# The subtraction for the low halves of the queries moves one unit later on VectorE, behind that unit's maxima (decoder block, one core)

## Chip, cores, metric

One NeuronCore of a Trainium2 chip runs the whole program. The metric is the device time in microseconds (us) of one execution, from the first instruction to the last. The four compute engines are TensorE (PE, its weight loads PEld), VectorE (DVE), ScalarE (ACT) and GpSimd (POOL). Each works through its own list of instructions in order and waits on semaphores; SyncE (SP) issues most of the DMAs.

## The reference

`x` has shape (2, 1024, 256), float32, 2048 tokens in all. Three blocks follow one another, each with a residual sum and a layer norm without scale:

```
x = layernorm(x + attn(x))             # a linear state-space mixer: u = x W_in + b_in, h = h A + u Bm,
                                       # y = (h C' + u D') * sigmoid(x W_gate + b_gate), y W_out + b_out
x = layernorm(x + xattn(x, ctx, ctx))  # cross attention, 16 heads of 16, 64 keys a batch row:
                                       # Q = x Wq + bq, softmax(Q K' / 4) V, then Wo
x = layernorm(x + ffn(x))              # router, softmax, each of 8 experts takes its top 256 tokens,
                                       # silu up and down products, weighted scatter-add
```

The change lies in the second block. The product of queries and keys has to be near float32, so the queries Q are split into a rounded high half `QH` and the rest `QL = Q - QH`.

## The kernel before

**Tiles and units.** The tokens form 16 tiles of 128 rows, four tiles to a block (n = 0 to 3). From the mixer's output product to the router's logits, the middle of the kernel is one software pipeline: `for g in UNITS` (g = -5 to 31) stands in the program of each engine, and every stage handles the tile `t = g - LAG[stage]`. The lags are z1 -5 (mixer output, first residual and norm), mx 2 (products for the row maxima), nmt 6 (transposed maxima, by blocks), sc 7 (scores), pv 11 (weighted values), att 12, z2 13, x2t 14 and lg 15. So unit 5 holds tile 10 of z1, tile 3 of mx, and so on. I name a unit by its g and write q(n, c) for half c of the query product of block n, QH(n, c) and QL(n, c) for its two halves.

**The queries.** TensorE computes q(n, 0) in unit 4n and q(n, 1) in unit 4n + 1 (`queries`, line 1411, product at L1415), both near the end of the unit, behind the products for the maxima (`high_scores`, L1427). Both go to the same PSUM bank, number 1 (`Q_BANK = 1`, line 363). Before a product may start a bank, `turn` (line 1204) waits until the bank's previous contents are taken:

```
k, u = turn_of[name]
if u:
    pe.wait_ge(moved[k], u)
```

ScalarE rounds the bank plus the bias into QH (L1066, unit 4n + c) and signals `q_hi`. VectorE then subtracts, `QL = (bank + bias) - QH` (L1999), and this instruction signals `moved` for the bank, so it is what gives bank 1 back. SyncE waits for both halves of a block (lines 633 and 634) and then issues twelve DMAs that lay QH, QH and QL into `QS` (L643), the operand of the scores (L1451) from unit 4n + 7. In units 14 and later bank 1 is used by other products; x2t(0) in unit 14 is the first, and it waits for QL(3, 1).

**The order on VectorE in a unit.** The residual sum of z1 (L1876), in units 1 and 5 the gating of a later block (`gated`, two multiplications at L1864, which wait for products of TensorE at L1383), the two maxima of tile g - 2 (L1893, live in units 2 to 17) with the statistics of z1 between and behind them (L1881, L1886), the rounding of the maxima into a high and a low part (L1906, L1911), the inverse sums and the attention values (L1954, L1961, from unit 11), then the QL of this unit, then from unit 12 `ATL` (L2005) and from unit 13 the second residual and norm. The maxima go to TensorE to be transposed (L1435), ScalarE copies them to `QS` (L1054 to L1057). The first norm of a tile goes on to GpSimd (L807 to L812) and to ScalarE (L978); four tiles of it are transposed (L1408), copied (L1034) and make the operand of q of the next block.

Of the kernel before, what the change touches and what calls it, by code (L numbers as in the profile page):

```python
# [17 lines left out]
def decoder_block(  # L18
# [3 lines left out]
    F32, F32R, BF16 = mybir.dt.float32, mybir.dt.float32r, mybir.dt.bfloat16  # L22
# [3 lines left out]
    ALU, ACT, AX = mybir.AluOpType, mybir.ActivationFunctionType, mybir.AxisListType  # L26
# [3 lines left out]
    KC = D // P  # L30
# [39 lines left out]
    SECOND_LATER = 2  # L70
    SECOND_LAST = 4
    CENTRE_UNIT = -4
    RAW_UNIT = NT + LAG["sc"]
    UNITS = range(LAG["z1"], NT + LAG["lg"] + 1)
    LEVELS = [1 << k for k in range(7)]
# [3 lines left out]
    with es:  # L79
# [9 lines left out]
        def place(name, shape, dt, at=None):  # L89
            size = 2 if dt in (BF16, F16, I16) else 4  # L90
            for s in shape[1:]:
                size *= s
            size = -(-size // 32) * 32
            if at is None:
                at = top[0]
                top[0] += size
            assert at + size <= 229344, (name, at + size)
            t = nc.alloc_sbuf_tensor_at(name, shape, dt, offset=at)
            offset_of[name] = at
            end_of[name] = at + size  # L100
            return t
# [45 lines left out]
        bq_c = place("bq_c", [P, KC], F32)  # L147
# [22 lines left out]
        QH = place("QH", [P, 2, KC, BLK], F32R, offset_of["XH"])  # L170
        QL = place("QL", [P, 2, KC, BLK], F32R, offset_of["XL"])
# [133 lines left out]
        def sem(name):  # L305
            return es.enter_context(nc.semaphore(name))
# [5 lines left out]
        def live(g, stage):  # L312

            return 0 <= g - LAG[stage] < NT
# [6 lines left out]
        def block_of(g, stage):  # L321

            t = g - LAG.get(stage, 0)
            return t // TPB if 0 <= t < NT and t % TPB == 0 else None
# [13 lines left out]
        def product(name, k):  # L338
            turn_of[name] = (k, uses[k])
            uses[k] += 1  # L340
# [55 lines left out]
        for g in UNITS:  # L396
            n = block_of(g, "x1t")
# [3 lines left out]
            if live(g, "z1"):  # L401
                product(("z1", g - LAG["z1"]), 6 + g % 2)
            if g == CENTRE_UNIT:
                product("wrm", 0)
# [68 lines left out]
        def bank_of(name):  # L473
            return bank[turn_of[name][0]]

        def wait_filled(eng, name):

            k, u = turn_of[name]
            eng.wait_ge(filled[k], u + 1)
# [14 lines left out]
        def queries_over(eng):  # L494
            wait_filled(eng, ("mx", NT - 1, KC - 1))
            eng.wait_ge(bo_added, NB)
            for r in range(2):
                eng.wait_ge(qs_in[r], 16 * 3 * 4 * (NB // 2))
# [8 lines left out]
        def sem_moved(name):  # L507
            return moved[turn_of[name][0]]
# [26 lines left out]
        q_hi, qs_in = sem("q_hi"), [sem("qs_in0"), sem("qs_in1")]  # L535
# [180 lines left out]
        def _(pool):  # L716
# [104 lines left out]
            for g in UNITS:  # L821
# [3 lines left out]
                if n is not None:  # L825
                    if n == 0:
# [4 lines left out]
                        .then_inc(bo_added, 1)  # L831
                if g == RAW_UNIT:
                    queries_over(pool)
# [367 lines left out]
        def _(pe):  # L1201
# [200 lines left out]
            def transposed(n):  # L1402

                pe.wait_ge(ln1_out, TPB * (n + 1))
                for c in range(KC):
                    o = turn(("x1t", n, c))
                    for s in range(TPB):
                        last = pe.transpose(o[:, s * P:(s + 1) * P], X[:, TPB * n + s, c * P:(c + 1) * P], ident[:])  # L1408
                    last.then_inc(filled[c], 1)
# [80 lines left out]
            def router_sums():  # L1490
                pe.wait_ge(bias2_in, 16 * (6 + NG))
                pe.wait_ge(pool_consts, 1)
                o = turn("wrm")
                for c in range(KC):
                    last = pe.matmul(o[:, 0:32], ones_f[:], wr_s[:, c, :], start=(c == 0), stop=(c == KC - 1))
                last.then_inc(sem_filled("wrm"), 1)
# [18 lines left out]
            for g in UNITS:  # L1515
                if live(g, "z1"):
                    mixer_out(g - LAG["z1"])
                if block_of(g, "x1t") is not None:
                    transposed(block_of(g, "x1t"))
                if g == CENTRE_UNIT:  # L1520
                    router_sums()
# [197 lines left out]
        def _(dve):  # L1719
# [150 lines left out]
            def add(which, t, name):  # L1870

                if t % TPB == 0:
                    dve.wait_ge(xb_added if which == 1 else bo_added, t // TPB + 1)
                wait_filled(dve, name)
                r = X[:, t, 0:D]
                dve.tensor_tensor(r, bank_of(name)[:, 0:D], r, ALU.add).then_inc(sem_moved(name), 1)  # L1876
# [37 lines left out]
            def biased(n):  # L1914
                if n == 0:
                    dve.wait_ge(bias2_in, 16 * (6 + NG))
                wait_filled(dve, ("lgt", n))
                got = bank_of(("lgt", n))[:, 0:P].rearrange("p (s e) -> p s e", s=TPB)[:, :, 0:E]
                k = norm_at[2, TPB * n]
                assert [norm_at[2, TPB * n + s] for s in range(TPB)] == list(range(k, k + TPB))  # L1920
                to = lgt[:, TPB * n:TPB * n + TPB, :]
                dve.wait_ge(ln_pool, k + TPB)
                link(dve.tensor_tensor(to, got, rstd[:, k:k + TPB].unsqueeze(2).to_broadcast([P, TPB, E]), ALU.mult))
                dve.tensor_tensor(to, to, br_all[:].unsqueeze(1).to_broadcast([P, TPB, E]), ALU.add)\
                    .then_inc(sem_moved(("lgt", n)), 1)

            def centred():
                wait_filled(dve, "wrm")
                dve.scalar_tensor_tensor(wr_s[:], bank_of("wrm")[:, 0:32].unsqueeze(1).to_broadcast([P, KC, 32]), -1.0 / D,
                                         wr_s[:], ALU.mult, ALU.add).then_inc(sem_moved("wrm"), 1)  # L1930
# [34 lines left out]
            for g in UNITS:  # L1965
                z1, mx, pv, z2 = [g - LAG[k] for k in ("z1", "mx", "pv", "z2")]
                if live(g, "z1"):
                    add(1, z1, ("z1", z1))
                if g == CENTRE_UNIT:
                    centred()  # L1970
                for n in (2, 3):
                    if g == Y_UNIT[n]:
                        gated(n)
                if live(g - 1, "z2") and z2 - 1 < LATE:
                    mean_variance(2, z2 - 1)
                if live(g, "mx"):
                    maxima(mx, 0)
                if live(g, "z1"):
                    statistics(1, z1, ("z1", z1))
                if live(g, "mx"):  # L1980
                    maxima(mx, 1)
                if live(g, "z1"):
                    mean_variance(1, z1)
                n = batch_of(g, 1)
                if n is not None and n < NB - 2:
                    biased(n)
                if live(g, "mx"):
                    maxima_high(mx)
                if live(g, "pv"):
                    inverse_sums(pv)  # L1990
                if live(g, "mx"):
                    maxima_low(mx)
                if live(g, "pv"):
                    attended(pv)
                for c in range(KC):
                    n = block_of(g - c, "q")
                    if n is not None:
                        dve.wait_ge(q_hi, KC * n + c + 1)
                        dve.scalar_tensor_tensor(QL[:, n % 2, c], bank_of(("q", n, c))[:], bq_c[:, c:c + 1],  # L1999
                                                 QH[:, n % 2, c].bitcast(F32), ALU.add, ALU.subtract)\  # L2000
                            .then_inc(sem_moved(("q", n, c)), 1)
                if live(g, "att"):
                    t = g - LAG["att"]
                    dve.wait_ge(ath_made, t + 1)
                    dve.tensor_tensor(ATL[:, t % 2].rearrange("p c k -> p (c k)"), bank_of(("att", t))[:, 0:D],  # L2005
                                      ATH[:, t % 2].rearrange("p c k -> p (c k)").bitcast(F32), ALU.subtract)\
                        .then_inc(sem_moved(("att", t)), 1)
                if live(g, "z2"):
                    add(2, z2, ("z2", z2))
                    statistics(2, z2, ("z2", z2))  # L2010
                    if z2 >= LATE:
                        mean_variance(2, z2)
                n = batch_of(g, 1)
                if n is not None and n >= NB - 2:
                    biased(n)
                for part in TABLES_AT.get(g, ()):
                    masks(part)
                if z2 == NT - 1:
                    largest(0)
                if z2 == NT:  # L2020
                    probabilities(0)
# [164 lines left out]
            for step in expert_steps:  # L2186
# [14 lines left out]
                if step[0] == "up":  # L2201
# [6 lines left out]
                    if step[2] == 2 and e % GS == 0 and e // GS + 1 < NG:  # L2208
                        g = e // GS + 1
# [89 lines left out]
```

## Time and profile before

| what | value |
|---|---|
| median of three runs | 301.17 us (296.86, 304.80, 301.17) |
| span of the profiled execution, first to last instruction | 301.2 us |
| time of the profiled execution around its span | none listed; the span stands for it |
| PE busy | 249.7 us (83%) |
| DVE busy | 193.8 us (64%) |
| ACT busy | 159.7 us (53%) |
| POOL busy | 137.8 us (46%) |
| stretch with the eight QL, from the first to the last | 58.8 to 111.1 us |

A line of the timeline gives start, length, engine, line, operation with output and inputs, and in brackets how long the engine stood idle before it and what released it. Long TensorE products are pipelined, so the length of one line reaches beyond the start of the next.

### The profile page before, as it was taken

How to read it: one execution, taken by the hardware profiler on the slowest of the kernel's cores; microseconds unless marked ns; L12 is line 12 of the kernel's file. 1: busy time of each engine (PE TensorE's matmuls, PEld its weight loads, DVE VectorE, ACT ScalarE, POOL GpSimd, SP SyncE). 2: the span in 40 equal slices, each digit the busy share in tenths (PEclk: the TensorE clock that was granted, in tenths of full speed). 3: DMA queues.
4: the chain of work that ended last, by engine and by line, in shares of the span. 5: the costliest groups of instructions: out<-in, count | busy, mean ns of one | idle time of the engine just before them, and what ended most of it. 6: DMA issues, size and time to landing. Idle time of an engine off the chain costs nothing.

```text
span 301.2 us, 5168 instructions
## 1 busy us (share of the span) xinstructions
PE 249.7 (83%) x1689; PEld 205.1 (68%) x1689; DVE 193.8 (64%) x594; ACT 159.7 (53%) x336; POOL 137.8 (46%) x205
## 2 busy tenths in 40 slices
PE   8999999899988999999997111376599999999990
PEld 4756458575556879989895111336599999999890
DVE  1743357368957478848777788751267866776495
ACT  3654512525587356565324677212357987875454
POOL 6813955626253301555567976077453144443000
PEclk9999999999999799999999555557599999999998
DMA  6960013036192817469000399223226745522665
GB/s 185 291 139 16 1 31 77 0 70 139 32 209 64 181 42 150 114 164 307 4 1 1 111 394 291 86 73 108 71 55 160 204 71 113 125 33 26 159 218 209
DMA packets 33403, 35.59 MB, mean 118 GB/s; under 512 B 10338, under 2 KB 25698, under 8 KB 33122
## 3 DMA queue, kind: packets, MB, share of 16 engines
q1 hardware_dynamic: 29858, 30.90, 36.5%
q0 software_dynamic: 2784, 4.00, 7.8%
q10 hardware_dynamic: 736, 0.38, 0.4%
q8 instruction: 14, 0.23, 0.3%
q14 instruction: 11, 0.09, 0.1%
HBM read 18.16 MB, written 8.19 MB: 87 GB/s over the span
## 4 chain that ended last, share of the span: by engine, by line
PE 58%; DVE 16%; ACT 10%; issue 5%; DMA 4%; POOL 2%; another core or an unknown queue 2%; SPq 1%; DVEq 0%; POOLq 0%; ACTq 0%
PE bank L1218 13%; PE bank L1464 9%; PE bank L1675 6%; PE bank L1415 4%; DVE junk L2042 3%; PE bank L1307 3%; PE bank L1383 2%; PE bank L1451 2%; DMA Y<-summed_rows 2%; PE bank L1398 2%; ACT bank L1135 2%; PE bank L1427 1%; PE bank L1228 1%; DMA summed_rows<-OUT,idx 1%
## 5 line engine op out<-in xcount | busy, mean ns | idle before, releaser
L881 POOL DMA_INDIRECT summed_rows<-OUT,idx x14 | 21.8, 1556 | 37.8 <-DVE OUT L2160 35.7
L807 POOL TENSOR_SCALAR var_eps<-mean_var 128x1 f32<-128x1 f32 x32 | 7.3, 227 | 59.4 <-DVE mean_var L1886 59.0
L1464 PEld LDWEIGHTS bank<-VB,PT 128*128 128x128 f32 x256 | 33.0, 194 | 1.6
L1464 PE MATMUL bank<-VB,PT 128*128 128x34 f32 x256 | 31.4, 270 | 0.0
L1135 ACT ACTIVATE bank<-bank,b_up_c 128x256 f32<-128x256 f32 (+1 forms) x48 | 19.5, 447 | 18.1 <-PE bank L1218 13.0
L1218 PE MATMUL bank<-FTH,WUH 128*128 128x256 f32 x94 | 28.4, 302 | 0.0
L1218 PE MATMUL bank<-FTL,WUH 128*128 128x256 f32 x94 | 27.6, 293 | 0.0
L1218 PE MATMUL bank<-FTH,WUL 128*128 128x256 f32 x94 | 27.6, 293 | 0.0
L1893 DVE TENSOR_REDUCE NMF<-bank 128x8 f32<-128x512 f32 x32 | 21.7, 681 | 8.1 <-PE bank L1427 8.0
L1675 PE MATMUL bank<-WDH,MH 128*128 128x256 f32 x80 | 23.2, 290 | 1.2 <-DVE ML L2174 1.2
L871 POOL DMA_INDIRECT XG<-routed_rows,idx x16 | 15.5, 971 | 18.1 <-DVE idx L2136 13.8
L1675 PE MATMUL bank<-WDH,ML 128*128 128x256 f32 x80 | 22.6, 282 | 0.0
L1675 PE MATMUL bank<-WDL,MH 128*128 128x256 f32 x80 | 22.6, 282 | 0.0
L992 ACT ACTIVATE PT<-bank 128x512 f32<-128x512 f32 x32 | 18.6, 596 | 5.8 <-PE bank L1451 5.7
L2170 DVE TENSOR_TENSOR ML<-bank,MH 128x512 fp32r<-128x512 f32 x16 | 11.0, 688 | 14.9 <-ACT MH L1141 14.9
L818 POOL TENSOR_SCALAR X<-X,mean_var,rstd 128x256 f32<-128x256 f32 x16 | 19.7, 1234 | 1.4
L808 POOL TENSOR_TENSOR rstd<-var_eps,neg_half 128x1 f32<-128x1 f32 x32 | 18.2, 570 | 2.7
L1218 PEld LDWEIGHTS bank<-FTL,WUH 128*128 128x128 f32 x94 | 19.4, 206 | 0.0
L1218 PEld LDWEIGHTS bank<-FTH,WUH 128*128 128x128 f32 x94 | 19.2, 204 | 0.0
L1218 PEld LDWEIGHTS bank<-FTH,WUL 128*128 128x128 f32 x94 | 18.9, 201 | 0.0
L1451 PE MATMUL bank<-QS,KS 128*128 128x512 f32 x32 | 15.5, 485 | 2.9 <-ACT QS L1054 1.3
L1415 PE MATMUL bank<-X,WQ 128*128 128x512 f32 x32 | 15.6, 608 | 1.5 <-ACT X L1034 1.5
(350 smaller groups left out, 743.4 us busy)
## 6 DMA issues: line engine op xcount, KB each, us to landing
WDR<-in_L_ffn_W_down SPq DMA_DIRECT2D x8, 640.0 KB
QS<-QH SPq DMA_DIRECT2D x32, 128.0 KB, 3.0
WUR<-in_L_ffn_W_up SPq DMA_DIRECT2D x4, 682.0 KB, 4.8
routed_rows<-X SPq DMA_DIRECT2D x2, 1056.0 KB, 10.0
X<-in_x SPq DMA_DIRECT2D x4, 512.0 KB, 5.1
QS<-QL SPq DMA_DIRECT2D x16, 128.0 KB, 3.0
summed_rows<-X SPq DMA_DIRECT2D x2, 1024.0 KB, 6.0
Y<-summed_rows SPq DMA_DIRECT2D x8, 256.0 KB, 5.5
```

The lines of the kernel that those rows point to most:

```text
L808: pool.tensor_tensor(rstd[:, at], var_eps[:, at], neg_half[:, 0:width], ALU.pow).then_inc(ln_pool, 1)
L818: pool.tensor_scalar(X[:, t, 0:D], X[:, t, 0:D], mean_var[:, k, 0:1], rstd[:, k:k + 1], ALU.subtract, ALU.mult).then_inc(ln2_out, 1)
L871: pool.indirect_dma_start(XG[:, s, :], None, routed, bass.IndirectOffsetOnAxis(ap=idx[:, s:s + 1].bitcast(U32), axis=0)).then_inc(gathered ...
L881: pool.indirect_dma_start(summed, bass.IndirectOffsetOnAxis(ap=idx[:, 2 * e + h:2 * e + h + 1].bitcast(U32), axis=0), OUT[:, (2 * e + h) % ...
L992: act.activation(PT[m % 2][:, j, :], bank_of(("sc", m, j))[:], ACT.Exp, scale=SCALE)\
L1135: last = act.activation(mid[0:w, i], mid[0:w, i], ACT.Silu, bias=b_up_c[0:w, g, f:f + 1])
L1218: last = pe.matmul(o, a, b, start=(n == 0), stop=(n == 3 * len(pairs) - 1))
L1415: last = pe.matmul(o[:, :], WQ[:, k, c * P:(c + 1) * P], X1[n][:, k], start=(k == 0), stop=(k == KC - 1))
L1451: pe.matmul(o[:, :], KS[:, j, m // 2, :], QS[:, r, j, :], start=True, stop=True)\
L1464: last = pe.matmul(o[:, j * 34:(j + 1) * 34], PT[m % 2][:, j, s * P:(s + 1) * P], VB[:, m // 2, j].rearrange("p h d -> p (h d)"), start=Tr ...
L1675: pe.matmul(o[:, 0:D], a[:, e % 4, f, cols], b[:, e % 3, f], start=(f == 0 and k == 0), stop=False)
L1893: dve.tensor_reduce(NMF[:, t % 2, c * half:(c + 1) * half], bank_of(name)[:].rearrange("p (h k) -> p h k", k=SE), AX.X, ALU.max, negate=Tr ...
```

## The change

The eight instructions QL(n, c) leave the end of unit 4n + c and stand in unit 4n + c + 1, behind the two maxima and the statistics of that unit and ahead of the rounding of the maxima. Their wait on `q_hi` and their signal stay as they are. ScalarE's rounding to QH, TensorE's order, SyncE's list and the numbering of the banks' uses are as before. The lines that follow line 73 of the old file have a number one higher in the new one, and QL has L1992 there.

```diff
@@ -70,6 +70,7 @@
     SECOND_LATER = 2
     SECOND_LAST = 4
     CENTRE_UNIT = -4
+    QL_LATER = 1
     RAW_UNIT = NT + LAG["sc"]
     UNITS = range(LAG["z1"], NT + LAG["lg"] + 1)
     LEVELS = [1 << k for k in range(7)]
@@ -1984,6 +1985,13 @@
                 n = batch_of(g, 1)
                 if n is not None and n < NB - 2:
                     biased(n)
+                for c in range(KC):
+                    n = block_of(g - c - QL_LATER, "q")
+                    if n is not None:
+                        dve.wait_ge(q_hi, KC * n + c + 1)
+                        dve.scalar_tensor_tensor(QL[:, n % 2, c], bank_of(("q", n, c))[:], bq_c[:, c:c + 1],
+                                                 QH[:, n % 2, c].bitcast(F32), ALU.add, ALU.subtract)\
+                            .then_inc(sem_moved(("q", n, c)), 1)
                 if live(g, "mx"):
                     maxima_high(mx)
                 if live(g, "pv"):
@@ -1992,13 +2000,6 @@
                     maxima_low(mx)
                 if live(g, "pv"):
                     attended(pv)
-                for c in range(KC):
-                    n = block_of(g - c, "q")
-                    if n is not None:
-                        dve.wait_ge(q_hi, KC * n + c + 1)
-                        dve.scalar_tensor_tensor(QL[:, n % 2, c], bank_of(("q", n, c))[:], bq_c[:, c:c + 1],
-                                                 QH[:, n % 2, c].bitcast(F32), ALU.add, ALU.subtract)\
-                            .then_inc(sem_moved(("q", n, c)), 1)
                 if live(g, "att"):
                     t = g - LAG["att"]
                     dve.wait_ge(ath_made, t + 1)
```

VectorE's list in units 0 and 1 of the kernel before (`filled` is TensorE's signal that a bank is full, `moved` that it is taken; the first row ends the statistics of unit 0):

```order
L1886 BN_AGGR mean_var<-bn_97 128x2 [waits ln_stats]
L1999 SCALAR_TENSOR_TENSOR QL<-bank,bq_c,QH 128x512 [waits q_hi]
L1876 TENSOR_TENSOR X<-bank,X 128x256 [waits filled7]
L1864 TENSOR_TENSOR G<-bank,G 128x512 [waits moved2,filled4]
L1864 TENSOR_TENSOR G<-bank,G 128x512 [waits moved3,filled5]
L1881 BN_STATS bn_97<-X 128x6 [waits moved7]
L1886 BN_AGGR mean_var<-bn_97 128x2 [waits ln_stats]
L1999 SCALAR_TENSOR_TENSOR QL<-bank,bq_c,QH 128x512 [waits q_hi]
```

and of the changed one, from the same place, two rows into unit 2:

```order
L1887 BN_AGGR mean_var<-bn_97 128x2 [waits ln_stats]
L1877 TENSOR_TENSOR X<-bank,X 128x256 [waits filled7]
L1865 TENSOR_TENSOR G<-bank,G 128x512 [waits moved2,filled4]
L1865 TENSOR_TENSOR G<-bank,G 128x512 [waits moved3,filled5]
L1882 BN_STATS bn_97<-X 128x6 [waits moved7]
L1887 BN_AGGR mean_var<-bn_97 128x2 [waits ln_stats]
L1992 SCALAR_TENSOR_TENSOR QL<-bank,bq_c,QH 128x512 [waits q_hi]
L1877 TENSOR_TENSOR X<-bank,X 128x256 [waits filled6]
```

QL(0, 0) moved behind the residual sum, both gatings and the statistics of unit 1. QL(0, 1) left the end of unit 1 and comes behind the maxima of unit 2.

VectorE's list in unit 5 of the kernel before, from QL(1, 0) at the end of unit 4 to QL(1, 1) and the residual sum of unit 6:

```order
L1999 SCALAR_TENSOR_TENSOR QL<-bank,bq_c,QH 128x512 [waits q_hi]
L1876 TENSOR_TENSOR X<-bank,X 128x256 [waits filled7]
L1864 TENSOR_TENSOR G<-bank,G 128x512 [waits moved4,filled4]
L1864 TENSOR_TENSOR G<-bank,G 128x512 [waits moved5,filled5]
L1893 TENSOR_REDUCE NMF<-bank 128x8 [waits filled2]
L1881 BN_STATS bn_97<-X 128x6 [waits moved7]
L1893 TENSOR_REDUCE NMF<-bank 128x8 [waits filled3]
L1886 BN_AGGR mean_var<-bn_97 128x2 [waits ln_stats]
L1906 CAST NMS<-NMF 128x8x2 [waits moved3,moved2]
L1911 TENSOR_TENSOR NMS<-NMF,NMS 128x8x2 [waits nm_hi]
L1999 SCALAR_TENSOR_TENSOR QL<-bank,bq_c,QH 128x512 [waits q_hi]
L1876 TENSOR_TENSOR X<-bank,X 128x256 [waits filled6]
```

and of the changed one:

```order
L1877 TENSOR_TENSOR X<-bank,X 128x256 [waits filled7]
L1865 TENSOR_TENSOR G<-bank,G 128x512 [waits moved4,filled4]
L1865 TENSOR_TENSOR G<-bank,G 128x512 [waits moved5,filled5]
L1894 TENSOR_REDUCE NMF<-bank 128x8 [waits filled2]
L1882 BN_STATS bn_97<-X 128x6 [waits moved7]
L1894 TENSOR_REDUCE NMF<-bank 128x8 [waits filled3]
L1887 BN_AGGR mean_var<-bn_97 128x2 [waits ln_stats]
L1992 SCALAR_TENSOR_TENSOR QL<-bank,bq_c,QH 128x512 [waits q_hi]
L1907 CAST NMS<-NMF 128x8x2 [waits moved3,moved2]
L1912 TENSOR_TENSOR NMS<-NMF,NMS 128x8x2 [waits nm_hi]
L1877 TENSOR_TENSOR X<-bank,X 128x256 [waits filled6]
```

QL(1, 0) now stands behind seven instructions of unit 5, and no QL stands between the maxima of unit 5 and the residual sum of unit 6. Units 9 and 13 have the same pattern, without the gatings.

## Rows read from the trace of the kernel before

**Rows 1.** The cores: span in us and mean granted TensorE clock.

```profile
core 0: 301.2 us, clock 0.912
```

**Rows 2.** Tile QL: what VectorE waited for, who waited for it (us, times), landing.

```profile
  ACT QH L1066: 11.0, 8
...
  PEld bank L1415: 0.2, 1
...
DMA to landing us min/median/max: 2.3/3.0/3.6
```

**Rows 3.** The chain that ended last, in order of time: start, us on it.

```profile
60.59 1.72 PE bank L1415 x4
...
77.89 0.75 DVE QL L1999
...
88.71 0.75 DVE QL L1999
...
110.37 0.31 DVE QL L1999
```

**Rows 4.** Timeline, unit 1, PE and DVE.

```profile
60.42 1.88 PE L1415 MATMUL bank<-X,WQ 128*128 128x512 f32 x4
60.63 0.69 DVE L1864 TENSOR_TENSOR G<-bank,G 128x512 f32<-128x512 f32 x1 [0.17 <-PE bank L1383]
...
61.69 0.18 DVE L1886 BATCH_NORM_AGGREGATE mean_var<-bn 128x2 f32<-128x6 f32 x1
```

**Rows 5.** Timeline, units 5 and 6, PE and DVE.

```profile
74.98 0.69 DVE L1864 TENSOR_TENSOR G<-bank,G 128x512 f32<-128x512 f32 x1 [0.17 <-PE bank L1383]
75.24 1.88 PE L1415 MATMUL bank<-X,WQ 128*128 128x512 f32 x4
...
76.96 1.03 PE L1398 MATMUL bank<-WOUT,G 128*128 128x256 f32 x4
...
77.29 0.18 DVE L1906 CAST NMS<-NMF 128x16 fp32r<-128x16 f32 x1
...
78.55 0.41 DVE L1876 TENSOR_TENSOR X<-bank,X 128x256 f32<-128x256 f32 x1
```

**Rows 6.** Timeline, units 9 and 10, PE, DVE and ACT.

```profile
88.89 0.40 PE L1427 MATMUL bank<-KM,QH 128*128 128x512 f32 x1
...
89.58 1.92 PE L1415 MATMUL bank<-X,WQ 128*128 128x512 f32 x4
89.71 0.68 DVE L1893 TENSOR_REDUCE NMF<-bank 128x8 f32<-128x512 f32 x1
...
91.42 0.18 DVE L1906 CAST NMS<-NMF 128x16 fp32r<-128x16 f32 x1
91.54 0.69 ACT L1066 ACTIVATE QH<-bank,bq_c 128x512 fp32r<-128x512 f32 x1 [1.37 <-PE bank L1415]
...
92.77 0.60 ACT L978 ACTIVATE X<-X,shift,rstd 128x256 f32<-128x256 f32 x1 [0.55 <-POOL shift L812]
```

**Rows 7.** Timeline, units 13 and 14, PE and ACT.

```profile
106.61 0.39 PE L1427 MATMUL bank<-KM,QH 128*128 128x512 f32 x1
...
107.65 1.96 PE L1415 MATMUL bank<-X,WQ 128*128 128x512 f32 x4
...
110.23 0.38 ACT L1073 ACTIVATE ATH<-bank 128x256 fp32r<-128x256 f32 x1
...
111.60 0.60 PE L1435 MATMUL bank<-ident,NMS 128*32 128x128 f32 x4 [0.59 <-DVE ATL L2005]
```

**Rows 8.** Windows: stretch, its us, busy time by engine, granted clock, DMA.

```profile
92.00:96.00 4.00, 3.01 (x20) 2.28 (x18) 3.59 (x9) 3.35 (x7) 1.43 (x4) 1.00 0.00 0
97.70:101.20 3.50, 3.50 (x17) 3.31 (x17) 1.50 (x6) 1.87 (x4) 1.19 (x1) 0.51 0.94 195
```

**Rows 9.** Timeline: the last copy of block 1, and its first scores.

```profile
89.20 0.60 SPq L643 DMA_DIRECT2D QS<-QL  x1
...
94.72 0.47 PE L1451 MATMUL bank<-QS,KS 128*128 128x512 f32 x1 [0.99 <-ACT QS L1054]
```

## The prediction, made before the changed kernel ran

> **What bounds the kernel now.** I read the span first, then the tile QL, then the chain that ended last, and then the timelines of PE, DVE and ACT through units 0 to 15, one beside the other, and the windows for the clock last. The span is 301.2 us [rows 1]. The tile view shows what the change is aimed at. Before its eight instructions VectorE stood idle for 11.0 us in all, waiting for ScalarE's QH. It also shows who waits for QL: almost nobody, 0.2 us once, on TensorE [rows 2]. So the 11.0 us are idle time of an engine that others seldom wait for. The reader should not take them for a gain. The chain says how much of them is: it passes through QL at three places, for 0.75, 0.75 and 0.31 us, 1.8 us together [rows 3]. Most of the rest of this stretch lies on TensorE, q(0, 1) in unit 1 among it (the piece at 60.59) [rows 3]. What delays TensorE there delays the end.
>
> **What the change does to a wait.** q(n, 0) and q(n, 1) share PSUM bank 1, and QL(n, 0) is what gives it back. Before, QL(n, 0) stood at the end of unit 4n and was done long before TensorE came to q(n, 1) near the end of unit 4n + 1. Now it stands behind the maxima and statistics of unit 4n + 1. TensorE finishes its inputs for those just before it wants q(n, 1), so in units 1, 5, 9 and 13 it must wait for VectorE to work through them and then for QL. Behind that wait on TensorE are the next tile's z1 and all later products. I work each out on the clock of the old trace, with 0.06 us from the end of QL to the start of the product as an estimate from the small gaps between releaser and released in the rows.
>
> Unit 1. The second gating starts at 60.63, and it had been idle 0.17 us for TensorE, so it starts no earlier without QL ahead of it. The last statistics stand at 61.69 for 0.18, so QL(0, 0) runs from 61.87 to 62.62 and q(0, 1) starts at 62.68 instead of 60.42 [rows 4]. That is +2.25 us on a TensorE that is on the chain, with nothing to hide it.
>
> Unit 5. The second gating again waited for TensorE (0.17 us, 74.98). QL(1, 0) takes the place of the rounding of the maxima at 77.29, ends at 78.04, and q(1, 1) starts at 78.10 instead of 75.24: +2.86 on TensorE. The chain goes on through z1 of tile 11, which TensorE starts at 76.96 + 2.86 = 79.82 and ends 1.03 later, at 80.85. Its residual sum on VectorE stood at 78.55, held there by QL(1, 1), which is now gone from its front [rows 5]. So +2.3 us, the removed QL already taken off. From there GpSimd, ScalarE's norm, its exponentials and the copy for q(2, 0) pass it on.
>
> Unit 9. The first maximum can start when its product ends, 88.89 + 0.40 = 89.29, 0.42 before its 89.71. The rounding behind the maxima then comes at 91.42 - 0.42 = 91.00, QL(2, 0) takes that place and ends at 91.75, q(2, 1) starts at 91.81 instead of 89.58: +2.2. QH(2, 1) on ScalarE starts at 91.54 + 2.2 = 93.74 and ends at 94.43. The norm of tile 14 is behind it on ScalarE, and the chain runs through that norm, then the copies of the maxima and the scores. It stood at 92.77 because of GpSimd's shift, so it moves by about 1.6, not 2.2 [rows 6]. I take +1.6.
>
> Unit 13. The second maximum starts when its product ends, 106.61 + 0.39 = 107.00, takes 0.68 (the size in rows 6), QL(3, 0) ends at 108.43, q(3, 1) starts at 108.5 instead of 107.65: +0.85. Then ATH ends at 110.61 + 0.85 = 111.46, and ATL, which had to stand behind QL(3, 1) until 110.37 + 0.75 = 111.12, now starts at 111.46. TensorE waits for ATL at 111.60 [rows 3, 7]. So +0.35.
>
> The sum is 2.25 + 2.3 + 1.6 + 0.35 = 6.5 us. The wait itself is not in the trace of before, except for those 0.2 us, so its price has bounds: from -1.8 (the three QL leave the chain and TensorE does not wait) to 2.25 + 2.86 + 2.2 + 0.85 = 8.2 (all of each delay reaches the end). I take 6.5, nearest to the rows that follow each delay.
>
> **Edits at no cost.** QL in units 2, 6, 10 and 14 delays the rounding of the maxima and the next residual sum by 0.75 us. No product of TensorE needs these soon, and before the next maxima VectorE mostly waits for TensorE again, which takes the delay up; without that cover it would be 0.75 us for each, 3.0 in all. The copies to QS start when QL(n, 1) is done and the queue is free. For block 1, the tightest, the last copy was issued at 89.20 and its scores started at 94.72, held by ScalarE's copy of the maxima [rows 9]. With the 3.0 us that a copy takes to land [rows 2], 2.5 us are to spare. That queue was held until the maxima's DMA anyway, and by unit 11 the scores themselves move by 1.6 us more than it does. SyncE's later loads stand behind waits that move with the rest. ScalarE and GpSimd have nothing added.
>
> **The clock.** The granted clock of TensorE fell once in this stretch, to 0.51 from 97.70 to 101.20 (the lower of its levels, 1.2 GHz, against 2.4). Before that, in 92 to 96, TensorE had been busy for 3.01 of 4 us [rows 8]. Three of the new waits leave it idle for 2.2 to 2.9 us in one piece, emptier stretches than that one. A fall costs at most half of 3.4 us, 1.7 us, where products are the bound. Behind unit 1 they are, behind units 5 and 9 the chain soon leaves TensorE and I count half. None of the new falls is in the trace: the bounds are 0 and 3 x 1.7 = 5.1. I take one whole and a half one, 1.7 + 0.85 = 2.5 us.
>
> The Trainium skill ("TensorE: Matmul & The Clock Gate", section "What's actually happening") lets a monitor of how busy the array has lately been set this clock. [...] The trace agrees so far as its one fall stands behind 3.01 busy us of 4 [rows 8], but it has no wait of over 2 us in this stretch to show more.
>
> So 301.2 + 6.5 + 2.5 = 310.2 us. The span of the profiled execution and the median of the runs (301.17) are the same number, so nothing is shifted. The three runs spread from 296.86 to 304.80, more than several terms here, and that goes into the range. About 2% (6.0 us) is what a measurement of this kernel can tell from no change, so the border is at 307.2.
>
> **Rivals.**
> First, the waits without a new fall of the clock: 301.2 + 6.5 = 307.7. For it: the one fall of before came behind small gaps, the longest in the rows 0.99 us [rows 9], so gaps alone may not be what brings one. Against it: the new ones are two to three times as long.
> Second, on the other side, the bank is free in time. Then TensorE does not wait for q(n, 1), and QL leaves the chain at its three places: 301.2 - 1.8 = 299.4 us, not slower. It decides at whether QL(n, 0) ends before 60.42, 75.24, 89.58 and 107.65. For it: 11.0 us of idle VectorE are removed [rows 2], so VectorE could run ahead. Against it: in units 1 and 5 its gatings wait for TensorE even so [rows 4, 5], which leaves QL(n, 0) 2 us late.
> Third, all three waits bring a fall that reaches the end whole: 301.2 + 6.5 + 5.1 = 312.8.
> Fourth, the copies to QS become the bound: if a block's twelve copies land behind their scores by as much as the shift of QL(n, 1), one unit of (89.58 - 75.24) / 4 = 3.6 us [rows 5, 6], less the 2.5 to spare [rows 2, 9], it is 1.1 us on top of the forecast, 311.3. Against it: the queue's order, as told above.
> That the change does not do what it says I leave out: the order of VectorE's list shows the move.
>
> **How the numbers follow.** Forecast 0.45, first rival 0.25, second 0.10, third 0.14, fourth 0.06. The range goes from 304.8, below the first rival by about half its waits' uncertainty and the runs' spread, to 313.8, one us above the third. It leaves out the second rival and a little at the top. Faster by over 2% would need much more than the second rival gives: 0.02. Within 2%: the rest of the second rival and half of the first, 0.20. Slower by over 2%: 0.78.
>
> **What would show it.** In the profile of the changed kernel the tile QL should have hardly any idle time before it, and TensorE at L1415 should wait for QL four times: about 2.2, 2.9, 2.2 and 0.9 us. The chain should pass VectorE's gatings, statistics, maxima and QL in units 1, 5 and 9. The granted clock should fall at least once more between 60 and 100. Copies to QS should land before their scores. The forecast is wrong if TensorE waits at q(n, 1) for less than 1 us a time, if those waits are there but the norms and exponentials behind them start no later (slack I have not seen), or if the scores wait for the QS copies.

## The result, and the profile after

The changed kernel takes 304.01 us (median of four runs, 302.74 to 304.74), the kernel before beside it 299.01 us (295.72 to 304.80). The ratio is 1.0271, with a 95% interval from 1.0211 to 1.0330: slower by 2.7%, about 8 us of 296. Two of the four executions of the kernel before (301.17 and 304.80) fell into a slower state that the ratio leaves out, so the difference of the two medians, 5.0 us, says less than the change costs.

The span of the changed kernel's profiled execution is 300.9 us, hardly another than the 301.2 of the kernel before. That pair of spans misleads. In the execution profiled before, VectorE and ScalarE stood still for several microseconds in the expert stage, on something that the profile calls remote and that is no part of the change. The waits of the kernel before, from 200 to 216 us (engine and line, what it waited for, us, times, longest):

```profile
DVE lh L2130 <- remote: 6.4, 1, 6.4
...
ACT bank L1135 <- remote: 3.5, 1, 3.5
```

So I compare the stretch in which the change acts. Its start is the first product of q(0, 0), its end the transposition of the router table (L1562 before, L1563 after), the first product behind the pipeline. I call the time between them the stretch. It was 167.99 - 56.02 = 111.97 us before and is 174.82 - 56.00 = 118.82 after, 6.85 more. A later profile of the kernel before, without the remote wait, has a span of 293.2 us and a stretch of 110.54; against it the changed kernel's span is 7.7 us longer and its stretch 8.28.

The tile QL after: its instructions; what VectorE waited for before them (the list is empty); who waited for them (us, times):

```profile
L1992 DVE SCALAR_TENSOR_TENSOR QL<-bank,bq_c,QH x8: 718/720/743, 61.8 to 121.0; 128x512 fp32r<-128x512 f32 x8
its engine sat idle before it (us, times) until:
who waited for it (us, times):
  PEld bank L1416: 8.9, 4
  PE bank L1416: 7.1, 4
```

This answers to [rows 2]. VectorE's 11.0 us of idle time before QL went to nothing, and 7.1 us of TensorE waiting for QL came in their place, four times. VectorE did not stop waiting either. Its waits after, from 55 to 125 us:

```profile
DVE X L1877 <- PE bank L1399: 16.1, 6, 4.6
DVE NMF L1894 <- PE bank L1428: 4.9, 6, 1.2
```

It waits for TensorE at the residual sum instead.

The four waits of TensorE in its timeline (start, length, in brackets the idle time before and its cause), answering to [rows 4 to 7]:

```profile
62.53 3.05 PE L1416 MATMUL bank<-X,WQ 128*128 128x512 f32 x4 [1.97 <-DVE QL L1992]
...
81.88 1.98 PE L1416 MATMUL bank<-X,WQ 128*128 128x512 f32 x4 [2.57 <-DVE QL L1992]
...
97.94 1.98 PE L1416 MATMUL bank<-X,WQ 128*128 128x512 f32 x4 [1.98 <-DVE QL L1992]
...
114.86 1.99 PE L1416 MATMUL bank<-X,WQ 128*128 128x512 f32 x4 [0.63 <-DVE QL L1992]
```

The first of them shows a second thing in its length: four products took 3.05 us there and 1.98 in the others. The chain that ended last in unit 1 and behind it (start, us, what), where [rows 3] had TensorE alone:

```profile
58.84 1.73 PE bank L1384 x4
60.60 0.69 DVE G L1865
61.29 0.34 DVE bn L1882
61.66 0.18 DVE mean_var L1887
61.84 0.65 DVE QL L1992
62.53 3.05 PE bank L1416 x4
65.58 1.50 PE bank L1399 x4
```

See how the chain leaves TensorE for VectorE's gating and statistics, passes QL and comes back. The granted clock after, in four windows of 4 us (us, busy time of PE, PEld, DVE, ACT, POOL with instructions, clock, DMA share, GB/s):

```profile
60.00:64.00 4.00, 2.03 (x5) 0.82 (x4) 2.28 (x5) 0.00 (x0) 1.06 (x3) 0.91 0.00 0
64.00:68.00 4.00, 4.00 (x11) 2.49 (x11) 0.43 (x1) 1.17 (x2) 0.00 (x0) 0.66 0.00 0
80.00:84.00 4.00, 2.12 (x6) 1.14 (x7) 2.09 (x7) 0.10 (x1) 1.06 (x3) 1.00 0.03 7
96.00:100.00 4.00, 2.06 (x6) 1.08 (x7) 2.15 (x7) 0.43 (x2) 1.97 (x4) 1.00 0.37 84
```

A clock of 1.00 is the upper of its two levels and 0.50 the lower; a number between them mixes the two. It fell once, behind the first wait. Behind the second and third, where TensorE was busy as little, it stayed at its upper level. The fall that the kernel before had near 98 us [rows 8] is not in this execution.

### The profile page after: what moved, and what is told of

The parts are those of the page before. It is cut to its first block, busy times and chain, and to the rows that moved or that the text cites. A ratio compares the mean times of both kernels' runs of the same rounds, so it can differ in the third digit from the quotient of the medians.

```text
span 300.9 us, 5168 instructions
## 1 busy us (share of the span) xinstructions
PE 249.2 (83%) x1689; PEld 202.8 (67%) x1689; DVE 193.2 (64%) x594; ACT 159.2 (53%) x336; POOL 143.9 (48%) x205
## 4 chain that ended last, share of the span: by engine, by line
PE 59%; DVE 19%; ACT 9%; DMA 5%; issue 5%; POOL 2%; DVEq 0%; SPq 0%; POOLq 0%; ACTq 0%
PE bank L1219 13%; PE bank L1465 8%; PE bank L1676 6%; PE bank L1416 6%; DVE junk L2043 3%; PE bank L1308 3%; PE bank L1399 3%; PE bank L1384 2%; PE bank L1452 2%; DMA X<-in_x 2%; DVE NMF L1894 2%; ACT bank L1136 1%; PE bank L1632 1%; DVE bn L1882 1%; DMA summed_rows<-OUT,idx 1%
## 5 line engine op out<-in xcount | busy, mean ns | idle before, releaser
L882 POOL DMA_INDIRECT summed_rows<-OUT,idx x14 | 26.6, 1898 | 28.0 <-DMA summed_rows<-OUT,idx 21.4
L1877 DVE TENSOR_TENSOR X<-bank,X 128x256 f32<-128x256 f32 x32 | 13.4, 418 | 18.7 <-PE bank L1399 18.6
L1416 PE MATMUL bank<-X,WQ 128*128 128x512 f32 x32 | 16.9, 654 | 8.6 <-DVE QL L1992 7.1
L872 POOL DMA_INDIRECT XG<-routed_rows,idx x16 | 16.8, 1048 | 14.9 <-DVE idx L2137 10.4
L1219 PEld LDWEIGHTS bank<-FTL,WUH 128*128 128x128 f32 x94 | 18.7, 199 | 0.0
L1219 PEld LDWEIGHTS bank<-FTH,WUH 128*128 128x128 f32 x94 | 18.5, 197 | 0.2 <-DVE FTL L2197 0.2
L1067 ACT ACTIVATE QH<-bank,bq_c 128x512 fp32r<-128x512 f32 x8 | 5.5, 688 | 24.8 <-PE bank L1416 24.8
```

The costliest lines, as they stand in the source:

```text
L872: pool.indirect_dma_start(XG[:, s, :], None, routed, bass.IndirectOffsetOnAxis(ap=idx[:, s:s + 1].bitcast(U32), axis=0)).then_inc(gathered ...
L882: pool.indirect_dma_start(summed, bass.IndirectOffsetOnAxis(ap=idx[:, 2 * e + h:2 * e + h + 1].bitcast(U32), axis=0), OUT[:, (2 * e + h) % ...
L1219: last = pe.matmul(o, a, b, start=(n == 0), stop=(n == 3 * len(pairs) - 1))
L1416: last = pe.matmul(o[:, :], WQ[:, k, c * P:(c + 1) * P], X1[n][:, k], start=(k == 0), stop=(k == KC - 1))
```

## The experiments

My theory: the whole cost is TensorE waiting for bank 1 at q(n, 1), plus one fall of the clock that the first wait brings. The rivals: VectorE's new order costs by itself; the copies to QS come late; the clock falls for another reason.

In three profiled executions (the second half alone, two other banks, QL(n, 0) behind the residual sum) the clock was often at its lower level early in the program, and everything behind it starts 8.8 us later (q(0, 0) at 64.8 instead of 56.0). Marks that the expectations give in absolute time are therefore read as the stretch, which does not contain that part; the mean clock within the stretch is 0.99 to 1.00 in these three as well. The expectations of the second half alone and of two other banks were reckoned from the first profile of before, with its fall of the clock, so their stretches (111.0 and 113.4 us) came out 1.4 and 1.3 too long.

The results together. The ratio is against the kernel before on the same chip.

| kernel | waits of TensorE for q(n, 1), us | stretch, us | against 110.54, us | ratio (95% interval) |
|---|---|---|---|---|
| before, second profile | none | 110.54 | | |
| before, first profile | none | 111.97 | +1.43 | |
| changed | 1.97, 2.57, 1.98, 0.63 | 118.82 | +8.28 | 1.0271 (1.0211 to 1.0330) |
| second half alone | none | 109.59 | -0.95 | 0.9990 (0.9947 to 1.0033) |
| first half alone | 1.97, 2.56, 1.98, 0.63 | 119.67 | +9.13 | 1.0296 (1.0094 to 1.0498) |
| two other banks | 1.97, 0.63 in units 9, 13 | 112.10 | +1.56 | 1.0081 (1.0039 to 1.0124) |
| waits filled | as changed | 117.14 | +6.60 | 1.0203 (1.0050 to 1.0357) |
| QL(n, 0) between the maxima | 1.44, 1.57, 0.98, 0 | 113.89 | +3.35 | 1.0158 (1.0110 to 1.0206) |
| QL(n, 0) behind the residual sum | 0.25 in unit 9 | 109.77 | -0.77 | 0.9988 (0.9959 to 1.0016) |
| the wait alone | 0.79, 1.84, 1.63, 0.25 | 115.44 | +4.90 | 1.0191 (1.0142 to 1.0240) |

### The second half alone

QL(n, 0) at the end of unit 4n, as before the change; QL(n, 1) one unit later. `query_low(c, later)` is the block of the change as a function; in this diff the first call stands behind the maxima.

```diff
+                query_low(1, QL_LATER)
                 if live(g, "mx"):
                     maxima_high(mx)
...
                 if live(g, "pv"):
                     attended(pv)
+                query_low(0, 0)
```

> Only QL(n, 1) moves one unit later, QL(n, 0) stays at the end of unit 4n. The mark is the start of the transposition of the router table (first product behind the pipeline; 167.99 us in the kernel before, 174.82 in the changed one). Theory (the cost is TensorE waiting for bank 1, which QL(n, 0) gives back): TensorE waits for QL at most 0.3 us in all, and QL(1, 1) and QL(3, 1) leave the chain, so the mark comes at about 167.0 and the time is 1 us under the kernel before. Rival (any QL behind the maxima loads VectorE or delays the copies to QS): the mark moves up by a good part of the 6.8 us, to 170 or later.

Measured: no wait of TensorE for QL, and a stretch of 109.59 us, 0.95 under that of the kernel before. Between the two marks the chain passes QL once, in unit 8 (QL(2, 0), which was not moved), where [rows 3] have it three times. From its chain, start, us, what:

```profile
89.26 3.77 DMA QS<-NMT
...
96.23 0.70 ACT QH L1067
...
96.95 0.75 DVE QL L1970
```

So half of the moved instructions cost nothing. The gain comes in two pieces. q(2, 0) starts 29.40 us behind q(0, 0) instead of 29.94, 0.54 earlier, and not the whole 0.75 of QL(1, 1): the first row shows what ends last in its place, the DMA that brings the row maxima into `QS`, for which the scores ahead of q(2, 0) now wait 0.66 us. The other 0.41 come in unit 13. The rival falls: QL behind the maxima is no burden where nobody waits for its bank.

### The first half alone

The two calls above with c exchanged: `query_low(0, QL_LATER)` behind the maxima, `query_low(1, 0)` at the end.

> Only QL(n, 0) moves one unit later, QL(n, 1) stays at the end of unit 4n + 1. Theory: the four waits of TensorE are all there, 7 us in sum, and QL(n, 1) is back on the chain in units 5 and 13, 0.4 us each, so the mark stands at about 175.6, a little later than in the changed kernel. Rival (both halves cost alike): about 171.4, half of the way.

Measured: the four waits of the changed kernel to 0.01 us, and a mark at 175.66 us (q(0, 0) starts at 55.99 here). The loss is all in the first halves, the ones that give back the bank that TensorE wants within the same unit. QL(n, 1) in its old place costs 0.85 us more, as expected.

### Two other banks

```diff
         Q_BANK = 1
+        Q_BANKS = {(0, 1): 0, (1, 1): 4}
...
-                    product(("q", block_of(g - c, "q"), c), Q_BANK)
+                    product(("q", block_of(g - c, "q"), c), Q_BANKS.get((block_of(g - c, "q"), c), Q_BANK))
```

> The changed kernel, but q(0, 1) goes to bank 0 and q(1, 1) to bank 4, which are free in units 1 and 5; blocks 2 and 3 as changed. VectorE's list is that of the changed kernel. Theory: the waits of 2.0 and 2.6 us in units 1 and 5 go, and the fall of the clock behind unit 1 with them; q(2, 0) starts at about 85.4 instead of 92.19, and the mark comes at about 169.4 (the waits of units 9 and 13 stay, 1.6 + 0.4 us). Rival (VectorE's new order is slow by itself): the mark stays near 174.8.

Measured: q(2, 0) starts 29.50 us behind q(0, 0), against 29.94 in the second profile of before and 36.19 in the changed kernel. Its q rows (the two of units 1 and 5 have no wait, that of unit 9 still has):

```profile
69.11 1.88 PE L1417 MATMUL bank<-X,WQ 128*128 128x512 f32 x4
...
83.91 1.88 PE L1417 MATMUL bank<-X,WQ 128*128 128x512 f32 x4
...
99.95 1.98 PE L1417 MATMUL bank<-X,WQ 128*128 128x512 f32 x4 [1.97 <-DVE QL L1993]
```

VectorE's list is exactly that of the changed kernel here. With the shared bank the loss of units 1 and 5 is gone, so the order on VectorE is not its cause; units 9 and 13, still on one bank, keep theirs, and the stretch is 1.56 us longer than that of before. A wait of 1.0 us of the scores for QL(1, 1), which now holds their bank 4, is new. q(2, 0) starts 0.1 us later than with the second half alone (29.40), so it cost at most that.

### The waits filled

```diff
+    FILL = {1: 8, 5: 11, 9: 8}
...
                     if block_of(g - c, "q") is not None:
+                        if c == 1 and g < 12:
+                            keep_busy(0, FILL[g])
                         queries(block_of(g - c, "q"), c)
```

> The changed kernel, with 8, 11 and 8 products of ones into bank 0 (free there) on TensorE ahead of q(n, 1) in units 1, 5 and 9, so that it is busy in the wait; the waits themselves stay as long. Theory (the fall of the clock behind unit 1 is due to the idle wait and costs 1.8 us): the granted clock stays at 1.00 from 60 to 68, the group of q(0, 1) takes 1.98 instead of 3.05 us, the mark comes at about 173.0. Nothing changes behind units 5 and 9, where the clock did not fall. Rival (the clock falls for another reason): mark at 174.8, clock 0.66 in 64 to 68.

Measured: the clock stays up (same columns as above), and the product behind the wait takes 1.98 us:

```profile
60.00:64.00 4.00, 3.76 (x13) 1.46 (x12) 2.40 (x5) 0.00 (x0) 1.06 (x3) 1.00 0.00 0
64.00:68.00 4.00, 4.00 (x19) 3.18 (x17) 1.26 (x3) 1.86 (x3) 0.00 (x0) 1.00 0.00 0
```

```profile
62.65 1.98 PE L1417 MATMUL bank<-X,WQ 128*128 128x512 f32 x4 [0.24 <-DVE QL L1995]
```

The stretch is 117.14 us, 1.68 less than the changed kernel's, and the difference is there by q(1, 0) already (16.59 us behind q(0, 0) instead of 18.28). That is the price of the fall behind unit 1. The remaining 6.60 us are the waits alone. That idleness in the wait brought the fall is likely, but not shown: the two profiles with the wait of 1.97 us left empty have it and the one with it filled has not, and a fall can come in one execution and be missing in the next, as the second profile of before shows.

### QL(n, 0) between the two maxima

```diff
                 if live(g, "mx"):
                     maxima(mx, 0)
+                query_low(0, QL_LATER)
                 if live(g, "z1"):
                     statistics(1, z1, ("z1", z1))
```

> The changed kernel, but QL(n, 0) stands behind the first maximum of unit 4n + 1 (in unit 1 behind the gatings) instead of behind both maxima and the statistics; QL(n, 1) as changed. A smaller dose of the same wait. Theory: TensorE waits for QL about 1.4, 1.6, 1.0 and 0 us (4.0 in sum instead of 7.1), and the mark, counted from the start of q(0, 0), falls from 118.8 to about 115.5, or 114 if the clock does not fall behind unit 1. Rival (it matters only that QL is in the later unit): 118.8 as before.

Measured: 1.44, 1.57 and 0.98 us, none in unit 13, 4.0 in sum. The stretch is 113.89, and the clock did not fall. A smaller wait, a smaller loss, in the same later unit: the later unit by itself does not set the loss.

### The kernel before, a second profile

> The kernel before, a second profile. Theory: the fall of the clock near 98 us is not fixed to the program and may be missing here; then the stretch from q(0, 0) to the mark takes 110.6 us instead of 112.0, and the change alone costs 6.85 + 1.4 = 8.2 us there, as the ratio of the runs says (8.1). Rival (the fall belongs to that place in the kernel before): 112.0 again, with the clock at about half from 97.7 to 101.2 counted from the same start.

Measured: 110.54 us. This execution took 295.02 us (its span is 293.2), and many of this kernel lie between 294 and 296. The windows of [rows 8] in this profile:

```profile
92.00:96.00 4.00, 3.03 (x18) 2.24 (x17) 3.37 (x10) 3.38 (x6) 1.43 (x5) 1.00 0.14 31
97.70:101.20 3.50, 3.50 (x28) 3.15 (x28) 2.10 (x6) 2.20 (x6) 1.81 (x1) 1.00 0.95 196
```

TensorE is as busy from 92 to 96 as it was (3.03 us against 3.01), and the clock does not fall. The fall of [rows 8] belongs to that execution, not to the kernel. Against this profile the change costs 8.28 us, which agrees with the 8 us of the ratio.

### QL(n, 0) behind the residual sum

```diff
                 if live(g, "z1"):
                     add(1, z1, ("z1", z1))
+                query_low(0, QL_LATER)
...
+                query_low(1, QL_LATER)
```

> QL(n, 0) stands in unit 4n + 1 right behind the residual sum of z1, ahead of gatings and maxima; QL(n, 1) one unit later behind the maxima, as in the change. Theory: TensorE waits for QL at most 0.4 us in all, QL(1, 1) and QL(3, 1) are off the chain, and the stretch from q(0, 0) to the mark takes about 109.6 us, as with the second half alone; the time is 1 us (0.3%) under the kernel before. Rival (time depends on the unit in which QL stands): over 112.

Measured: a stretch of 109.77 us, one wait of 0.25 us, in unit 9. All eight QL stand in the later unit, as in the change, and the loss is absent. This and the second half alone are the best two versions. Their stretch is 0.8 to 1.0 us under that of before, but the ratios, 0.9988 and 0.9990, have intervals that contain 1, so a gain in whole time is not shown.

### The wait alone

```diff
                     if block_of(g - c, "q") is not None:
+                        if c == 1:
+                            wait_moved(pe, ("mx", g - LAG["mx"], 1) if live(g, "mx") else ("y", 2, 1))
                         queries(block_of(g - c, "q"), c)
```

> The kernel before with its order on VectorE untouched; only TensorE gets a wait more: q(n, 1) waits for the second maximum of its unit (in unit 1 for the second gating). Theory (the wait of TensorE is the whole cost): waits of about 1.0, 2.0, 1.7 and 0.4 us, and the stretch from q(0, 0) to the mark grows by 4 to 5 us over the kernel before without its fall of the clock (110.6), to about 115, and 1.7 more if the clock falls behind unit 1. Rival (the order of VectorE is the cost): it stays at 110.6 to 112.

Measured, the waits of TensorE in the kernel before with one wait more (columns as above):

```profile
PE bank L1415 <- DVE NMF L1895: 3.7, 3, 1.8
...
PE bank L1415 <- DVE G L1866: 0.8, 1, 0.8
```

and a stretch of 115.44 us, 4.90 more. VectorE's list is that of the kernel before. The wait costs without the order, and in units 1 and 5 of the kernel with two other banks the order costs nothing without the wait.

## Why the prediction was right, point by point

**The waits.** The second profile of before and the kernel with the waits filled both ran without a fall of the clock while TensorE worked (the filled one shows the lower level only in the last 1.1 us before the mark, where TensorE does nothing), so their difference is the sum of 6.5 us by itself. Counted from q(0, 0): q(1, 0) 14.35 and 16.59 us, q(2, 0) 29.94 and 34.49, the scores that the prediction's unit 9 delays 40.46 and 46.63, the transposed maxima that its unit 13 delays 54.15 and 60.74, the mark 110.54 and 117.14. The rows of these scores and of the transposed maxima, in the second profile of before and in the filled kernel:

```profile
96.89 0.47 PE L1451 MATMUL bank<-QS,KS 128*128 128x512 f32 x1 [0.27 <-ACT PT L992]
...
110.58 0.60 PE L1435 MATMUL bank<-ident,NMS 128*32 128x128 f32 x4 [0.59 <-DVE ATL L2005]
```

```profile
102.75 0.47 PE L1453 MATMUL bank<-QS,KS 128*128 128x512 f32 x1 [0.27 <-ACT PT L994]
...
116.86 0.60 PE L1437 MATMUL bank<-ident,NMS 128*32 128x128 f32 x4 [0.19 <-DVE ATL L2009]
```

| step | forecast, us | measured, us |
|---|---|---|
| unit 1 | 2.25 | 16.59 - 14.35 = 2.24 |
| unit 5, QL(1, 1) taken off | 2.3 | 4.55 - 2.24 = 2.31 |
| unit 9 | 1.6 | 6.17 - 4.55 = 1.62 |
| unit 13, behind ATH | 0.35 | 6.59 - 6.17 = 0.42 |
| sum | 6.5 | 6.60 |

The steps agree to 0.1 us, but two of them hold some luck. In unit 1 the forecast puts q(0, 1) 2.25 us later. It starts 2.13 later, as QL began 0.1 us earlier than forecast and took 0.72 us instead of 0.75, and only q(1, 0), which the table uses, is 2.24 later. In unit 9 the path was another. The prediction follows QH(2, 1) on ScalarE to the norm behind it. In the filled kernel the chain leaves q(2, 1) on TensorE, over z1 and the scores, to the transposition of the maxima (L1437), for which ScalarE's copy waits:

```profile
96.35 1.98 PE bank L1417 x4
98.33 0.86 PE bank L1400 x4
...
99.65 0.45 PE bank L1437 x4
...
100.13 0.58 ACT QS L1056
```

ScalarE's own row before the copy, behind QH and the norm:

```profile
99.46 0.60 ACT L994 ACTIVATE PT<-bank 128x512 f32<-128x512 f32 x1
```

It ends at 100.06, 0.07 us before the copy starts. The two paths are nearly equally long, so the wrong one gave the right number.

In the four units q(n, 1) starts 2.13, 2.73, 2.13 and 0.8 us late in the filled kernel (forecast 2.25, 2.86, 2.2, 0.85). The idle times in the rows of the changed kernel (1.97, 2.57, 1.98, 0.63) are some 0.15 less each, because the row of a product reaches that far beyond the start of the next one. One reading of the prediction is also too comfortable: QL(n, 0) was not done long before q(n, 1) in the kernel before. From the end of the one to the start of the other it was 0.90, 1.37, 0.12 and 1.17 us in the four blocks. The 0.12 is block 2, whose rows are:

```profile
88.71 0.75 DVE L1999 SCALAR_TENSOR_TENSOR QL<-bank,bq_c,QH 128x512 fp32r<-128x512 f32 x1 [1.27 <-ACT QH L1066]
...
89.58 1.92 PE L1415 MATMUL bank<-X,WQ 128*128 128x512 f32 x4
```

**The clock, mis-sized.** The term was 1.7 + 0.85 = 2.5 us. The fall that was counted whole came, behind unit 1, and cost 1.68. The one that was counted half, behind unit 5 or 9, did not come. That is the excess of the forecast, 9.0 us against 8.28 between the marks and about 8 by the ratio.

**The Trainium skill's rule** ("TensorE: Matmul & The Clock Gate", "What's actually happening") lets a monitor of how busy the array has lately been set the clock. In the profile of the changed kernel that alone does not tell the waits apart: the clock fell behind the first, with TensorE busy for 2.03 us of 60 to 64, and stayed at 1.00 behind the other two, with 2.12 and 2.06 of 4 us. The third rival, a fall behind all three, did not come in this profile or in that of the first half alone.

**The base.** The forecast of 310.2 us was put on a span of 301.2, which held the remote wait of 6.4 us and the chance fall of 1.43. The prediction takes span and median for the same number; where both are listed, the time is 1.8 us over the span (302.74 and 300.9, 295.02 and 293.2), so their agreement at 301.2 was chance. With a fourth run the kernel before has its median at 299.01, and two of the four executions were long ones. The time after is 304.01 where the forecast's absolute number was 310.2. The difference was forecast well (9.0 against about 8), the absolute time less well. Put on the base of the prediction, the ratio gives 1.0271 x 301.17 = 309.3 us, inside the range (304.8 to 313.8); the median itself lies 0.8 us under its lower end.

**Edits at no cost.** QL in units 2, 6, 10 and 14 were free, as the second half alone shows. The twelve copies of QH and QL to QS never were the bound; no wait of the scores for them appears in the waits of the changed kernel. The scores wait 0.91 us once for the DMA of the maxima into QS, off the chain there and on it with the second half alone. Of the 1.8 us of QL on the chain, QL(1, 1) and QL(3, 1) held 0.75 + 0.31 = 1.06 [rows 3]; the second half alone takes these two off it and gains 0.54 + 0.41 = 0.95, so less came back in one place than QL had on the chain (0.54 of 0.75) and a little more in the other.

**The rivals.** Waits without a new fall of the clock: 6.60, reached only with the filled waits. Bank free in time: this is what the two other banks, and QL behind the residual sum, make true by force, and then the loss is gone where they do so. Copies as the bound: not seen.

## What to carry to other kernels

Before an instruction is moved back because its engine stands idle ahead of it, look for what its signal gives back. Here a subtraction frees a PSUM bank that TensorE wants again soon: q(0, 1) starts 4.40 us behind q(0, 0) in the kernel before, and the bank had been free for 0.9 us by then, in block 2 for 0.12. The idle 11 us of VectorE were the cheap side of that exchange. The two instructions of a pair can differ: the one whose bank is wanted next must be early, the other can go late for free.

A span of one profiled execution can hide a change of 8 us behind a chance wait of 6; compare a stretch between two marks that enclose the change and little else.

## What the hardware showed that I had not expected

Idle TensorE time does not bring a fall of the clock reliably. It fell behind a wait of 1.97 us in unit 1 (twice: changed kernel and first half alone, not with the wait filled), did not behind 2.57 and 1.98 us in units 5 and 9 of the same executions, and fell near 98 us in one execution of the kernel before behind nothing longer than 0.99 us, while a second execution of it had none. Why these differ stays open.

The clock can also stay at its lower level for long with TensorE busy. In the profiled execution of the second half alone, 4 us windows and one of 20 us, columns as above:

```profile
18.00:22.00 4.00, 3.31 (x16) 1.73 (x16) 1.46 (x4) 2.11 (x5) 0.00 (x0) 0.93 0.42 18
22.00:26.00 4.00, 4.00 (x13) 2.21 (x12) 0.64 (x2) 1.36 (x4) 0.00 (x0) 0.50 0.29 70
26.00:46.00 20.00, 19.42 (x57) 11.23 (x57) 5.81 (x17) 6.47 (x14) 14.56 (x9) 0.60 0.00 0
```

and of the last of these windows in the kernel before:

```profile
26.00:46.00 20.00, 18.87 (x76) 11.21 (x74) 10.02 (x26) 7.26 (x14) 14.60 (x9) 1.00 0.06 15
```

So in the same part of the program, with TensorE nearly always busy in both, the clock is low for most of 20 us in one execution and high throughout in the other. That is 8.8 us lost by the start of q(0, 0), in a part that the edits do not touch, and it was there in three of the ten profiles. With the remote wait it may account for much of the spread of the kernel before (294 to 309 us in 20 runs); no profile of that kernel caught it, so this is not shown. What the remote wait in the expert stage is, was not tried.
